# The expert layer's output products turned over: weights stationary, picked values moving

## The chip, the cores and the metric

The kernel runs on the 8 cores of one Trainium2 chip, each with two of the 16 sequences; the cores do not exchange anything. The time is the device time of the slowest core, in microseconds. Before the change it is 285.51 us (median of 3 runs, 284.92 to 285.63).

## The reference, cut to what matters

Each sequence of 256 tokens by 128 channels goes through six layers, each added to the stream x: a linear layer, an attention with a recurrence, the linear layer again, an expert layer, a gated linear attention, and the expert layer again. The change is in the expert layer, which thus runs four times on a core: run 0 and run 1 are the first expert layer of sequence 0 and of sequence 1, runs 2 and 3 the second.

```python
q = (x @ w_q).reshape(b, n, HEADS, DIM_HEAD).transpose(0, 2, 1, 3)
k = (x @ w_k).reshape(b, n, HEADS, DIM_HEAD).transpose(0, 2, 1, 3)
gates = sigmoid((x @ w_gate).reshape(b, n, HEADS, EXPERTS).transpose(0, 2, 1, 3))
gm = one_hot(argmax(gates, axis=-1), EXPERTS) * gates
values = einsum('bhne,ehdk,bnd->bhnk', gm, value_experts, x)
...                                    # causal softmax attention of q and k
out = einsum('bhij,bhjk->bhik', attn, values)
out = einsum('bhne,ehkd,bhnk->bhnd', gm, output_experts, out)
return out.sum(axis=1)                 # x = x + 0.5 * this
```

There are 8 heads of 64 and 8 experts. For every token and head one expert is picked. The last `einsum` with the sum over heads is what the change touches: for each head and expert, the attention's output of 64 channels, set to zero where that expert is not picked, times a 64x128 matrix, all summed into 256 tokens by 128 channels.

## The kernel before, in words

Every engine has a program of its own, written out by hand; they meet in semaphores. The order on each engine is set by tables of points (`GLA_AT`, `FRONT_AT` and others): a stage calls `beside.until(point)` and `following.until(point)` at its own points, and the work of another stage that is due there is issued. Beside run 0 stands the second sequence's attention, beside runs 1 and 2 the gated linear attention of sequence 0 and 1, beside run 3 nothing. `following` is the front of the next run (norm, gates, queries and keys), issued within the output stage of the run before.

A run of the expert layer (`moe_tensor`, `moe_scalar`, `moe_vector`, `moe_sync`) goes as follows.

- Scores of two heads at a time (`score_rows`, L1109 and L1111), their masked row maxima on VectorE (`largest`, L1305), exponentials on ScalarE (L1224). Between them TensorE computes all experts' values for 128 tokens at a time (`expert_values`, L1126 to L1128), and VectorE selects the picked ones (`select`, L1293). An expert product waits for the selection two before it.
- `turn_masks` (L1136): the one-hot masks of the picked experts are turned by two transposes into the accumulator bank; they go to HBM and come back spread over the partitions.
- Then the probabilities are turned, eight more expert values are computed and selected, and `weigh` (L1165) multiplies probabilities and values.
- The output stage: for g from 0 to 15 VectorE makes a picked tile (L1339), 128 rows (two heads of 64) by two experts by 256 tokens, in one of three buffers; TensorE multiplies it (`expert_outputs`, L1179). There the picked tile is the stationary operand, 128 tokens at a time, and the expert's 128x128 matrix moves. The sum of all 64 products of 128x128 lies in bank `acc` as tokens by channels, in its first half. VectorE then adds 0.5 times the sum to x in one instruction (L1344), which posts `x_done`.

`x_done` is waited for by the norm of the next layer (`ln_stats`, L164), by `turn_masks` and the third head's scores of the next run, which write to the same bank, and by the output's store for runs 2 and 3. VectorE's instruction L1344 stands in its queue ahead of all work of the next run. On TensorE the next run's first scores stand right behind the last output product, and the turned masks behind those.

In the order of the engines below, `moe_picked` and `all_turned_place` are the buffers of the picked tiles, `all_pack_moe_o` the experts' output matrices, `all_pack_ffn` holds the identity matrix, and `bank` is any bank of PSUM.

Of the kernel before, what the change touches and what calls it, by code (L numbers as in the profile page):

```python
# [932 lines left out]
def moe_stage(nc, k):  # L933
    s = Stage(nc, k, "moe")
    share_norm(s)

    free = k.mixer.first_probs[:].rearrange("p h t -> p (h t)")
    values = k.mixer.vaug[0][:].rearrange("p t h e -> p (t h e)")
    s.qT, s.kT = s.sb("qT", [P, PAIRS, T]), s.sb("kT", [P, PAIRS, T])
    s.probs = free[:, 0:EH * CAUSAL].rearrange("p (h t) -> p h t", t=CAUSAL)  # L940
    s.oT = free[:, EH * CAUSAL:EH * CAUSAL + PAIRS * T].rearrange("p (g t) -> p g t", t=T)
    s.probsT = k.turned_place[:, 0:EH * CAUSAL].rearrange("p (h t) -> p h t", t=CAUSAL)
    rest = k.turned_place[:, EH * CAUSAL:].rearrange("p (n j t) -> p n j t", j=2, t=T)
    s.picked = [rest[:, 0], rest[:, 1], s.sb("picked", [P, 2, T])[:]]
    s.values = values.rearrange("p (t h e) -> p t h e", t=TILES, h=EH)
    s.n_high = s.sb("n_high", [P, B, T], F32R)
    s.n_low = s.sb("n_low", [P, B, T], F32R)
    s.gates = s.sb("gates", [P, TILES * EH, NE])
    s.ranked = s.sb("ranked", [P, TILES * EH, NE])
    s.best = s.sb("best", [P, TILES * EH])  # L950
    s.top_gate = s.sb("top_gate", [P, TILES * EH])
    s.onehot = s.sb("onehot", [P, TILES, EH, NE])
    s.minus_max = s.sb("minus_max", [P, EH, TILES])
    s.sums = s.sb("sums", [P, TILES * EH])
    s.masksT = s.sb("masksT", [EH * NE, T], BF16)
    s.coefsT = s.sb("coefsT", [TILES * EH, P])
    s.masks = s.sb("masks", [P, PAIRS, NE, T], BF16)
    s.coefs = s.sb("coefs", [P, PAIRS, T])
    s.masks_out = nc.dram_tensor("masks_out", (EH * NE, T), BF16, kind="Internal").ap()
    s.coefs_out = nc.dram_tensor("coefs_out", (EH, T), F32, kind="Internal").ap()  # L960
    s.coef = s.sb("coef", [P, TILES * EH])
    (s.coef_ready, s.nT_ready, s.q_psum, s.q_ready, s.k_psum, s.k_ready, s.logits_psum, s.gate_exp_ready,
     s.onehot_ready, s.rows_ready, s.max_done, s.experts_ready, s.selected, s.exp_done, s.probs_turned, s.probsT_ready,
     s.o_ready, s.oT_ready, s.picked_ready, s.picked_used, s.x_done, s.low_ready, s.masks_turned, s.masksT_ready,
     s.coefs_turned, s.coefsT_ready, s.masks_stored, s.coefs_stored, s.masks_loaded, *s.coefs_loaded) = s.sems(
        "coef_ready", "nT_ready", "q_psum", "q_ready", "k_psum", "k_ready", "logits_psum", "gate_exp_ready",
        "onehot_ready", "rows_ready", "max_done", "experts_ready", "selected", "exp_done", "probs_turned", "probsT_ready",
        "o_ready", "oT_ready", "picked_ready", "picked_used", "x_done", "low_ready", "masks_turned", "masksT_ready",
        "coefs_turned", "coefsT_ready", "masks_stored", "coefs_stored", "masks_loaded", "coefs_loaded", "other_coefs_loaded")
    return s  # L970
# [113 lines left out]
def moe_tensor(pe, k, s, r, beside, following):  # L1084
# [29 lines left out]
    def expert_values(j):  # L1114
# [12 lines left out]
        pe.matmul(out, high, k.experts_low[:, e, :], start=False, stop=False)  # L1127
        pe.matmul(out, low, k.experts_high[:, e, :], start=False, stop=True).then_inc(s.experts_ready, 1)  # L1128

    def turn_masks():  # L1130

        pe.wait_ge(s.onehot_ready, r + 1)
        if r:
            pe.wait_ge(s.x_done, r)
        for t in range(TILES):
            ins = pe.transpose(s_banks[2][0:EH * NE, t * P:(t + 1) * P], s.onehot[:, t].rearrange("p h e -> p (h e)"), w["ident"])  # L1136
        ins.then_inc(s.masks_turned, 1)
# [33 lines left out]
    def expert_outputs(g):  # L1171
# [3 lines left out]
        pe.wait_ge(s.picked_ready, of(r, g + 1, SPREADS))  # L1175
        p, e = g // (NE // 2), 2 * (g % (NE // 2))
        for j in range(2):
            for t in range(TILES):
                ins = pe.matmul(acc[:, t * C:(t + 1) * C], s.picked[g % 3][:, j, t * P:(t + 1) * P], w["moe_o"][:, p, e + j, :],  # L1179
                                start=(g == 0 and j == 0 and t == 0), stop=(g == SPREADS - 1 and j == 1), skip_group_check=True)  # L1180
        ins.then_inc(s.picked_used, 1)

    beside.until(AT_START)
    for p in range(PAIRS):
# [1 line left out]
            pe.wait_ge(s.masksT_ready, r + 1)  # L1186
        score_rows(p)
        if p == 0:
            if r == 0:
                expert_values(0)  # L1190
            turn_masks()
        beside.until(AT_HEAD + 2 * p - 0.5)
        for h in (2 * p, 2 * p + 1):
            if r or h:
                expert_values(h)
            beside.until(AT_HEAD + h)
    for h in range(EH):
# [9 lines left out]
    for g in range(SPREADS):  # L1207
        expert_outputs(g)
        beside.until(AT_OUT + g)
        following.until(AT_OUT + g)  # L1210


def moe_scalar(act, k, s, r, beside, following):
# [29 lines left out]
    for g in range(SPREADS):  # L1243
        beside.until(AT_OUT + g)
        following.until(AT_OUT + g)


def moe_pool(beside, following):
# [34 lines left out]
def moe_vector(dve, chain, k, s, r, beside, following):  # L1283
# [42 lines left out]
    for g in range(SPREADS):  # L1326
# [13 lines left out]
                          s.oT[:, p, :].unsqueeze(1).broadcast_to([P, 2, T]), ALU.mult).then_inc(s.picked_ready, 1)  # L1340
        beside.until(AT_OUT + g)
        following.until(AT_OUT + g)
    dve.wait_ge(s.picked_used, of(r, SPREADS, SPREADS))
    dve.scalar_tensor_tensor(flat(seq(k, n)), acc[:, 0:TILES * C], 0.5, flat(seq(k, n)), ALU.mult, ALU.add).then_inc(s.x_done, 1)  # L1344

# [428 lines left out]
```

## Time and profile before

| what | value |
|---|---|
| median of 3 runs | 285.51 us |
| the profiled execution's own time | 285.16 us |
| its span on core 3, the slowest | 283.4 us |
| spans of the 8 cores | 280.8 to 283.4 us |
| TensorE busy | 260.3 us, 92% of the span |
| VectorE busy | 210.0 us, 74% |
| ScalarE busy | 126.3 us, 45% |
| GpSimd busy | 56.4 us, 20% |
| chain that ended last | TensorE 59%, VectorE 24%, issue 6%, ScalarE 5%, GpSimd 3% |

The span runs from the first to the last instruction on a core; the rest of the profiled execution's time lies around it. The chain of waits is followed back from the last instruction, at each step to what released it or to the instruction before it on its engine. Matmuls are pipelined: a row's duration is longer than the distance to the next one, so what a stream of them costs is read from the distance of their starts, or from the chain, which cuts each at the start of the next. A product of two f32 operands appears as two instructions, a transpose as one.

### The profile page before, as it was taken

To read this page: it belongs to the slowest core of one execution; us is meant where nothing else is said; L and a number is where in the kernel's file an instruction comes from. 1 tells how busy PE (TensorE), PEld (TensorE's weight loads), DVE (VectorE), ACT (ScalarE), POOL (GpSimd) and SP (SyncE) were. 2 spreads that over 40 slices of the span, in tenths; PEclk is the share of its full clock that TensorE was granted. 3 is DMA by queue.
4 is the path that set the end of the run, shared out by engine and by line. 5 is a ranking of instruction groups with operands and counts; after the bars stand their busy time and mean duration, and the time that the engine had idled before them with its cause. 6 is when DMAs were issued, how large, how long until landed. Compare 5 with 4: busy or idle time off the path is not lost.

```text
span 283.4 us, 5184 instructions; the slowest of 8 cores (280.8 to 283.4 us)
## 1 busy us (share of the span) xinstructions
PE 260.3 (92%) x1942; PEld 198.8 (70%) x1942; DVE 210.0 (74%) x522; ACT 126.3 (45%) x360; POOL 56.4 (20%) x55
## 2 busy tenths in 40 slices
PE   8889989999989999999986998999869989999996
PEld 6577775457855567988664687886646879767795
DVE  2659779938776448867789777686996876797773
ACT  2154466831678962032793420427835113387000
POOL 4403034993100002110013313100134121000000
PEclk9799999999999999999999799999997999999999
DMA  6996000000009230000750100007511000084100
GB/s 159 321 340 217 2 0 0 3 0 2 0 11 220 76 75 0 2 0 2 164 139 33 45 0 2 0 8 166 130 26 54 0 2 0 24 197 127 53 0 19
DMA packets 7561, 18.57 MB, mean 66 GB/s; under 512 B 1072, under 2 KB 4592, under 8 KB 7280
## 3 DMA queue, kind: packets, MB, share of 16 engines
q1 hardware_dynamic: 7536, 18.24, 24.4%
q8 instruction: 15, 0.25, 0.4%
q14 instruction: 10, 0.08, 0.1%
HBM read 17.81 MB, written 0.43 MB: 64 GB/s over the span
## 4 chain that ended last, share of the span: by engine, by line
PE 59%; DVE 24%; issue 6%; ACT 5%; POOL 3%; DMA 1%; POOLq 0%; DVEq 0%; ACTq 0%
PE bank L1179 15%; PE bank L1126 5%; PE bank L191 4%; PE bank L1127 4%; PE bank L1128 4%; DVE all_states L476 4%; DVE mixer_vaug L1293 4%; PE bank L818 3%; PE bank L1152 3%; PE bank L802 2%; DVE all_turned_place L1339 2%; PE bank L982 2%; PE bank L1165 2%; DVE all_stats L164 2%; PE bank L495 2%
## 5 line engine op out<-in xcount | busy, mean ns | idle before, releaser
L1293 DVE COPY_PREDICATED mixer_vaug<-moe_onehot,bank 128x512 f32<-128x512 uint32 x64 | 45.1, 728 | 17.1 <-PE bank L1128 16.9
L1179 PE MATMUL bank<-all_pack_moe_o,all_turned_place 128*128 128x128 f32 x352 | 44.7, 278 | 1.4 <-DVE all_turned_place L1339 0.8
L1179 PEld LDWEIGHTS bank<-all_pack_moe_o,all_turned_place 128*128 128x128 f32 x352 | 41.5, 192 | 3.4 <-DVE all_turned_place L1339 1.7
L191 PE MATMUL bank<-all_clock_rows 128*128 128x256 bf16 x284 | 39.4, 287 | 1.1 <-POOL all_clock_rows L239 1.1
L1126 PE MATMUL bank<-all_experts_high,moe_n_high 128*128 128x512 f32 x64 | 30.9, 483 | 7.6 <-DVE mixer_vaug L1293 7.5
L1339 DVE TENSOR_TENSOR all_turned_place<-moe_masks,mixer_probs 128x512 f32<-128x512 bf16 x44 | 31.5, 738 | 8.7 <-PE bank L1179 8.3
L191 PEld LDWEIGHTS bank<-all_clock_rows 128*128 128x128 bf16 x284 | 27.6, 103 | 9.9 <-issue 3.3
L1233 ACT ACTIVATE all_turned_place<-bank,moe_top_gate 128x256 f32<-128x256 f32 x64 | 23.4, 417 | 21.9 <-PE bank L1152 21.7
L1224 ACT ACTIVATE mixer_probs<-mixer_probs,moe_minus_max 128x128 f32<-128x128 f32 x64 | 28.3, 443 | 5.1 <-DVE moe_minus_max L1305 5.0
L476 DVE TENSOR_TENSOR_SCAN all_states<-all_decay,all_states 128x256 f32<-128x256 f32 x32 | 28.2, 920 | 0.5
L1127 PE MATMUL bank<-all_low_moe_v,moe_n_high 128*128 128x512 f32 x64 | 25.9, 405 | 0.0
L1128 PE MATMUL bank<-all_experts_high,moe_n_low 128*128 128x512 f32 x64 | 25.9, 405 | 0.0
L174 POOL TENSOR_TENSOR all_rstd<-all_var_eps,all_minus_half 128x2 f32<-128x2 f32 x12 | 9.5, 791 | 82.5 <-DVE all_var_eps L169 82.4
L1305 DVE CUSTOM_DVE_ANT_0 mixer_probs<-bank,all_pack_moe_masks 128x128 f32<-128x128 f32 x64 | 19.0, 353 | 4.9 <-PE bank L1111 4.5
L1126 PEld LDWEIGHTS bank<-all_experts_high,moe_n_high 128*128 128x128 f32 x64 | 12.5, 195 | 14.4 <-DVE mixer_vaug L1293 11.2
L1179 PE MATMUL bank<-all_pack_moe_o,moe_picked 128*128 128x128 f32 x160 | 21.7, 278 | 0.7 <-DVE moe_picked L1339 0.7
L485 POOL TENSOR_TENSOR all_prod<-all_states,all_qT 128x1024 f32<-128x1024 f32 x6 | 14.2, 2369 | 36.6 <-DVE all_states L476 36.6
L1179 PEld LDWEIGHTS bank<-all_pack_moe_o,moe_picked 128*128 128x128 f32 x160 | 19.5, 192 | 1.2 <-DVE moe_picked L1339 1.2
L1152 PE MATMUL bank<-all_pack_ffn,mixer_probs 128*128 128x128 f32 x96 | 17.0, 288 | 0.0
L1152 PEld LDWEIGHTS bank<-all_pack_ffn,mixer_probs 128*128 128x128 f32 x96 | 12.1, 147 | 5.5 <-issue 2.4
L1339 DVE TENSOR_TENSOR moe_picked<-moe_masks,mixer_probs 128x512 f32<-128x512 bf16 x20 | 13.8, 688 | 2.6 <-PE bank L1179 2.3
L1128 PEld LDWEIGHTS bank<-all_experts_high,moe_n_low 128*128 128x128 f32 x64 | 12.5, 195 | 2.9
(212 smaller groups left out, 433.9 us busy)
## 6 DMA issues: line engine op xcount, KB each, us to landing
moe_masks<-masks_out SPq DMA_DIRECT2D x32, 256.0 KB, 6.1
all_pack_moe_v<-in_moe_v SPq DMA_DIRECT2D x1, 2048.0 KB, 16.1
all_pack_moe_o<-in_moe_o SPq DMA_DIRECT2D x1, 2048.0 KB, 22.2
moe_coefs<-coefs_out SPq DMA_DIRECT2D x16, 128.0 KB, 3.2
all_pack_mix_back<-in_mix_back SPq DMA_DIRECT2D x1, 640.0 KB, 8.9
all_pack_moe_front<-in_moe_front SPq DMA_DIRECT2D x1, 608.0 KB, 10.4
all_pack_mix_front<-in_mix_front SPq DMA_DIRECT2D x1, 581.5 KB, 7.8
all_pack_gla<-in_gla SPq DMA_DIRECT2D x1, 520.5 KB, 22.6
```

The costliest lines, as they stand in the source:

```text
L191: pe.matmul(k.bank[bank][:, T:2 * T], k.clock_rows[:, 0:P], k.clock_rows[:], start=fresh, stop=True, skip_group_check=True)
L476: dve.tensor_tensor_scan(s.M[:, e, :], s.decay[:, n, :], s.kv[:, e, :], 0.0, ALU.mult, ALU.add).then_inc(s.scan_done, 1)
L1126: pe.matmul(out, high, k.experts_high[:, e, :], start=True, stop=False)
L1127: pe.matmul(out, high, k.experts_low[:, e, :], start=False, stop=False)
L1128: pe.matmul(out, low, k.experts_high[:, e, :], start=False, stop=True).then_inc(s.experts_ready, 1)
L1152: ins = pe.transpose(s_banks[h % 2][:, b * P:(b + 1) * P], s.probs[:, h, b * P:(b + 1) * P], w["ident"])
L1179: ins = pe.matmul(acc[:, t * C:(t + 1) * C], s.picked[g % 3][:, j, t * P:(t + 1) * P], w["moe_o"][:, p, e + j, :], start=(g == 0 and j == ...
L1224: ins = act.activation(s.probs[:, h, at], s.probs[:, h, at], ACT.Exp, scale=-1.0, bias=s.minus_max[:, h, t:t + 1], accum_out=s.sums[:, t * ...
L1233: ins = act.activation(s.probsT[:, h, at], s_banks[h % 2][:, at], ACT.Copy, scale=s.top_gate[:, t * EH + h:t * EH + h + 1])
L1293: dve.copy_predicated(s.values[:, t, :, :], s.onehot[:, t, :, e:e + 1].bitcast(U32).broadcast_to([P, EH, EK]), e_banks[j % 2][:, :].rearra ...
L1305: ins = dve.tensor_tensor_reduce(s.probs[:, h, at], s_banks[h % 3][:, at], k.w["mask_rows"][:, at], -1.0, -MASKED, ALU.add, ALU.min, s.min ...
L1339: dve.tensor_tensor(s.picked[g % 3], s.masks[:, p, e:e + 2, :], s.oT[:, p, :].unsqueeze(1).broadcast_to([P, 2, T]), ALU.mult).then_inc(s.p ...
```

## The change

The experts' matrices become the stationary operand, and the picked tile moves, with all 256 tokens at once: two products of 256 columns for each g where there were four of 128. The sum then lies as channels by tokens. At the end of a run ScalarE copies it to a new buffer `sumT` and halves it; TensorE turns it by two transposes into the second half of the bank; VectorE adds that to x. One semaphore, `sum_copied_or_turned`, counts both steps. The transposes of runs 0 to 2 are issued behind the first scores of the next run, those of run 3 at the very end. In the runs after the first, the first expert's values are now issued between them and the turned masks.

```diff
     s.coef = s.sb("coef", [P, TILES * EH])
+    s.sumT = s.sb("sumT", [C, T])
+    (s.sum_copied_or_turned,) = s.sems("sum_copied_or_turned")
...
+    def turn_sum(done):
+
+        pe.wait_ge(s.sum_copied_or_turned, 2 * done - 1)
+        for t in range(TILES):
+            ins = pe.transpose(acc[:, T + t * P:T + (t + 1) * P], s.sumT[:, t * P:(t + 1) * P], w["ident"])
+        ins.then_inc(s.sum_copied_or_turned, 1)
+
     def turn_masks():
...
         for j in range(2):
-            for t in range(TILES):
-                ins = pe.matmul(acc[:, t * C:(t + 1) * C], s.picked[g % 3][:, j, t * P:(t + 1) * P], w["moe_o"][:, p, e + j, :],
-                                start=(g == 0 and j == 0 and t == 0), stop=(g == SPREADS - 1 and j == 1), skip_group_check=True)
+            ins = pe.matmul(acc[:, 0:T], w["moe_o"][:, p, e + j, :], s.picked[g % 3][:, j, :],
+                            start=(g == 0 and j == 0), stop=(g == SPREADS - 1 and j == 1))
         ins.then_inc(s.picked_used, 1)
...
         if p == 0:
-            if r == 0:
-                expert_values(0)
+            if r:
+                turn_sum(r)
+            expert_values(0)
             turn_masks()
         beside.until(AT_HEAD + 2 * p - 0.5)
         for h in (2 * p, 2 * p + 1):
-            if r or h:
+            if h:
                 expert_values(h)
...
         following.until(AT_OUT + g)
+    if r == MOE_RUNS - 1:
+        turn_sum(MOE_RUNS)
...
+    act.wait_ge(s.picked_used, of(r, SPREADS, SPREADS))
+    act.activation(s.sumT[:], s_banks[2][:, 0:T], ACT.Copy, scale=0.5).then_inc(s.sum_copied_or_turned, 1)
...
-    dve.wait_ge(s.picked_used, of(r, SPREADS, SPREADS))
-    dve.scalar_tensor_tensor(flat(seq(k, n)), acc[:, 0:TILES * C], 0.5, flat(seq(k, n)), ALU.mult, ALU.add).then_inc(s.x_done, 1)
+    dve.wait_ge(s.sum_copied_or_turned, 2 * r + 2)
+    dve.tensor_tensor(flat(seq(k, n)), acc[:, T:T + TILES * C], flat(seq(k, n)), ALU.add).then_inc(s.x_done, 1)
```

TensorE at the first turn, from the last output products of run 0 on, before:

```order
L1179 MATMUL bank<-all_pack_moe_o,moe_picked 128x128 x4
L1179 MATMUL bank<-all_pack_moe_o,all_turned_place 128x128 x4
L1109 MATMUL bank<-moe_kT,moe_qT 128x128 x2
L1111 MATMUL bank<-moe_kT,moe_qT 128x256 x2
L1136 MATMUL bank<-all_pack_ffn,moe_onehot 64x128 x2
L1126 MATMUL bank<-all_experts_high,moe_n_high 128x512
L1127 MATMUL bank<-all_low_moe_v,moe_n_high 128x512
L1128 MATMUL bank<-all_experts_high,moe_n_low 128x512
```

And now, in the same place (lines are two to nine further down):

```order
L1187 MATMUL bank<-moe_picked,all_pack_moe_o 128x256 x2
L1187 MATMUL bank<-all_turned_place,all_pack_moe_o 128x256 x2
L1111 MATMUL bank<-moe_kT,moe_qT 128x128 x2
L1113 MATMUL bank<-moe_kT,moe_qT 128x256 x2
L1136 MATMUL bank<-all_pack_ffn,moe_sumT 128x128 x2
L1128 MATMUL bank<-all_experts_high,moe_n_high 128x512
L1129 MATMUL bank<-all_low_moe_v,moe_n_high 128x512
L1130 MATMUL bank<-all_experts_high,moe_n_low 128x512
L1145 MATMUL bank<-all_pack_ffn,moe_onehot 64x128 x2
```

The sum's transposes stand where the masks' stood, and those have moved behind the first three products of the experts' values.

ScalarE at the same turn, from the keys of run 1 on, with what each instruction waits for, before:

```order
L1025 ACTIVATE moe_kT<-bank 128x512 [waits moe_k_psum] x2
L1219 ACTIVATE moe_masksT<-bank 64x256 [waits moe_masks_stored,moe_masks_turned]
L1224 ACTIVATE mixer_probs,moe_sums<-mixer_probs,moe_minus_max 128x128 [waits moe_max_done]
L1224 ACTIVATE mixer_probs,moe_sums<-mixer_probs,moe_minus_max 128x256
...
L1240 ACTIVATE moe_coefsT<-bank 16x128 [waits moe_coefs_stored,moe_coefs_turned]
```

And now:

```order
L1027 ACTIVATE moe_kT<-bank 128x512 [waits moe_k_psum] x2
L1258 ACTIVATE moe_sumT<-bank 128x256 [waits moe_picked_used]
L1230 ACTIVATE moe_masksT<-bank 64x256 [waits moe_masks_stored,moe_masks_turned]
L1235 ACTIVATE mixer_probs,moe_sums<-mixer_probs,moe_minus_max 128x128 [waits moe_max_done]
L1235 ACTIVATE mixer_probs,moe_sums<-mixer_probs,moe_minus_max 128x256
```

The copy of the sum is put between the next run's keys and its masks; nothing else changes place on ScalarE, and VectorE's instructions keep their order.

## Rows read from the trace of the kernel before

**Rows 1.** The page: granted clock in 40 slices (tenths); the chain by line.
```profile
PEclk9799999999999999999999799999997999999999
...
PE bank L1179 15%; PE bank L1126 5%; PE bank L191 4%; PE bank L1127 4%; PE bank L1128 4%; DVE all_states L476 4%; DVE mixer_vaug L1293 4%; PE bank L818 3%; PE bank L1152 3%; PE bank L802 2%; DVE all_turned_place L1339 2%; PE bank L982 2%; PE bank L1165 2%; DVE all_stats L164 2%; PE bank L495 2%
```
**Rows 2.** The page's groups: line, engine, out<-in, count, busy us, mean ns.
```profile
L1179 PE MATMUL bank<-all_pack_moe_o,all_turned_place 128*128 128x128 f32 x352 | 44.7, 278 | 1.4 <-DVE all_turned_place L1339 0.8
L1179 PEld LDWEIGHTS bank<-all_pack_moe_o,all_turned_place 128*128 128x128 f32 x352 | 41.5, 192 | 3.4 <-DVE all_turned_place L1339 1.7
...
L1179 PE MATMUL bank<-all_pack_moe_o,moe_picked 128*128 128x128 f32 x160 | 21.7, 278 | 0.7 <-DVE moe_picked L1339 0.7
```
**Rows 3.** The chain in order of time, end of run 3: start us, us.
```profile
266.00 14.62 PE bank L1179 x128
...
280.64 0.42 DVE all_x L1344
```
**Rows 4.** The chain, output stage of run 0.
```profile
115.92 5.36 PE bank L1179 x48
122.44 1.07 POOL moe_n_low L1050
125.23 0.89 PE bank L1179 x8
127.55 4.50 PE bank L1179 x40
```
**Rows 5.** The timeline, first and second turn: start, duration, engine, [idle before, releaser].
```profile
132.07 0.42 DVE L1344 SCALAR_TENSOR_TENSOR all_x<-bank,all_x 128x256 f32<-128x256 f32 x1 [0.73 <-PE bank L1179]
132.82 0.41 PE L1136 MATMUL bank<-all_pack_ffn,moe_onehot 128*64 128x128 f32 x2
140.04 0.29 DVE L1305 CUSTOM_DVE_ANT_0 mixer_probs<-bank,all_pack_moe_masks 128x128 f32<-128x128 f32 x1 [1.25 <-PE bank L1111]
...
187.84 0.42 DVE L1344 SCALAR_TENSOR_TENSOR all_x<-bank,all_x 128x256 f32<-128x256 f32 x1 [0.73 <-PE bank L1179]
```
**Rows 6.** The chain, behind the first turn.
```profile
135.20 0.65 DVE mixer_vaug L1293
...
135.90 0.50 PE bank L1126
```
**Rows 7.** Groups by line and shape: L599.
```profile
L599 PE MATMUL bank<-all_pack_mix_back,all_z_relu 128*128 128x256 f32 x8 | 2.2, 392 | 0.0
```
**Rows 8.** The chain, from 58 to 72 us.
```profile
59.16 0.39 ACT mixer_oT L852
59.55 0.04 issue
...
60.69 0.86 PE bank L599 x4
...
71.15 0.45 PE bank L198 x2
```
**Rows 9.** The timeline, third turn and the first half of run 3.
```profile
244.37 0.41 PE L1136 MATMUL bank<-all_pack_ffn,moe_onehot 128*64 128x128 f32 x2
244.61 0.29 DVE L1305 CUSTOM_DVE_ANT_0 mixer_probs<-bank,all_pack_moe_masks 128x128 f32<-128x128 f32 x1 [0.56 <-PE bank L1111]
253.05 1.35 DVE L1293 COPY_PREDICATED mixer_vaug<-moe_onehot,bank 128x512 f32<-128x512 uint32 x2
253.83 0.50 PE L1126 MATMUL bank<-all_experts_high,moe_n_high 128*128 128x512 f32 x1
```
**Rows 10.** The chain: one f32r product of 256 columns, two picked tiles.
```profile
127.32 0.12 PE bank L983
...
168.40 1.20 DVE all_turned_place L1339 x2
```
**Rows 11.** Spans and mean granted clock of the cores.
```profile
core 3: 283.4 us, clock 0.982
core 5: 280.8 us, clock 0.994
```

## The prediction

> **What bounds the kernel now.** I read the page first, then its groups by line, the chain of waits in order of time, and last the timeline at the places where one run of the expert layer passes into the next (the turns). On the page the reader is to see that the line that the change turns over, L1179, is the largest part of the chain that ended last, 15% of the span [rows 1]. In the groups it is 352 and 160 instructions [rows 2]: 512 in all, 128 in each of the four runs. One product of 128x128 is two of these instructions, so a pair of experts (two experts by two token tiles) is 8, and a run has 16 pairs. The chain shows that two kinds of stretch have to be kept apart. In run 3 the output products stand on it without a break: 128 instructions in 14.62 us, and VectorE's sum starts 0.02 us behind them [rows 3]. In run 0 (runs 1 and 2 end alike) the next run's queries and keys wait in the middle of the stage for GpSimd (L1050, 1.07 us on the chain), and behind that comes what TensorE alone sets: one pair and then 40 instructions in 4.50 us [rows 4]. At the first two turns the chain goes on through VectorE: from the sum (L1344) at 132.07 through the layer norm and the row maxima to the first selection at 135.20, and only from there back to TensorE [rows 5, 6].
>
> **What the turned products save.** 48 instructions of 128 moving columns take 5.36 us in the chain [rows 4], 0.112 us each, so a pair costs 8 x 0.112 = 0.893 us. The nearest row for the new form is L599: f32, 128x128 stationary, 256 moving columns [rows 7]; four of its instructions take 0.86 us in the chain [rows 8], 0.215 us each. A pair is then 4 x 0.215 = 0.860 us. The saving is 0.033 us a pair: as many columns stream as before, only the fixed part of each instruction goes. Run 3 has 16 pairs; the first two are finished before VectorE has the third tile, so I count 14: 0.46 us. In each of runs 0 to 2 the six pairs behind GpSimd's wait count: 3 x 6 x 0.033 = 0.59 us. Ahead of that wait run 0 has about four pairs that decide when VectorE gets to the next norm, runs 1 and 2 one each; the rest waits for VectorE or GpSimd anyway: 6 x 0.033 = 0.20 us. Together 1.25 us. With nothing ahead of the wait it is 1.05, with all 64 pairs 2.1.
>
> In the Trainium skill, "TensorE: Matmul & The Clock Gate", section "Back-to-back issue gap", a sustained stream of weight loads and matmuls is put at about 81 ns a matmul for 128 columns and 131 ns for 512, so that fewer and longer matmuls gain far more than I count. As an estimate between these two figures 256 columns would take some 98 ns, 0.6 of two short ones, and the last run's 14.62 us would become about 9. The trace does not agree: L599's 215 ns are 1.9 times L1179's 112 ns [rows 4, 8]. The rule is kept as the second rival, priced from rows.
>
> **What the change adds at the end.** The sum now lies as channels by tokens: ScalarE copies it out, TensorE turns it back by two transposes, VectorE adds. For the add I take the old one's 0.42 us [rows 3], as it passes over the same 128x256 elements. Between the last product and the add stand now a ScalarE copy of 128x256 out of a PSUM bank, 0.39 us; 0.04 us from there to TensorE; two transposes of 128x128 on an idle TensorE, 0.45 us as in L198 [rows 8]; and a step of 0.02 us to VectorE as now [rows 3]. That is 0.90 us at the end of run 3, where nothing lies beside it and only the output's store follows. I hold 0.8 to 1.1 for it.
>
> **What it adds at the turns from run 0 to 1 and from 1 to 2.** Here the sum's transposes stand on TensorE behind the next run's first scores (L1109, L1111). ScalarE's copy would be through at 132.07 + 0.39 = 132.46, and the scores hold TensorE until 132.82, where the masks' transposes (L1136) start now [rows 5]. The scores hide the copy, which costs nothing here; with its 0.04 us to TensorE it would let the transposes start at 132.50, so without that cover the turn would be 0.32 us shorter, not longer. The sum's transposes take the masks' place: 132.82 + 0.41 + 0.02 = 133.25 is the start of VectorE's add, now 132.07 [rows 5], 1.18 us later. Queued behind the waiting add is everything on VectorE: the norm's statistics (for which GpSimd's power, the turned norm and so the whole linear attention wait), the row maxima (for which ScalarE's exponentials wait) and the selections (for which TensorE waits). On the chain they follow each other up to the first selection at 135.20, and 0.05 us after that TensorE's third expert product starts [rows 6]. TensorE has its slack on the other side: it has two expert products done by then and waits for the selection. So I let the 1.18 us through whole, at both turns (the second one's sum stands at 187.84, with the same 0.73 us of idle time in front [rows 5]): 2.36 us. Bounds at each: 0.25 us if only two more transposes on TensorE count, and 1.3 if the masks' transposes, now behind the first expert product, hold up something as well. They need the add finished, at 133.25 + 0.42 = 133.67, which is about when that expert product ends; the mask loads that hang on them are needed only in the next output stage.
>
> **The turn from run 2 to 3.** No norm follows there: VectorE goes from the sum straight to the row maxima, and now waits 0.56 us in between for the scores [rows 9]. Counted as above its add starts at 244.37 + 0.41 + 0.02 = 244.80 and ends at 245.22; the maxima start about 245.26 for 244.61, 0.65 us later, and the rest of the delay goes into that wait. TensorE itself gets two transposes more, 0.25 us. From there VectorE runs without a gap to its last pair of selections at 253.05, whose first half ends near 253.72, and the next expert product starts at 253.83 [rows 9]. VectorE's delay therefore reaches TensorE nearly whole: I take 0.60; bounds 0.25 (TensorE sets the pace) and 1.18 (nothing is absorbed).
>
> **Sum.** Against the profiled execution's own 285.16 us (span 283.4): -1.25 + 2 x 1.18 + 0.60 + 0.90 = +2.6, so 287.8. The median of the runs shown is 285.51, 0.35 above that execution, which would make 288.1; I say 288.0. With the bounds the sum lies between -2.1 + 0.5 + 0.25 + 0.8 = -0.55 and -1.05 + 2.6 + 1.18 + 1.1 = +3.8 us, or 284.6 to 289.3 from the two starting points.
>
> **Rivals.** First, the delay is swallowed. VectorE idles 1.25 us at 140.04, behind the first turn, waiting for TensorE's scores [rows 5]; if that is slack and TensorE's own queue sets the pace, only 0.25 us counts at each of three turns: -1.25 + 0.75 + 0.90 = +0.4, 285.6 to 285.9, no change. Against it: TensorE's work in front of 140.04 is released by the selection, which comes after the sum [rows 6], so that wait moves along.
>
> Second, faster. If not the streaming of columns but the change of weights held each L1179 instruction, the long form could run at the spacing of the other 128x256 products, 0.12 us as in L983 [rows 10]. VectorE's tiles, 0.60 us each in the chain (L1339) [rows 10], would bind next: in run 3 sixteen of them and two products with the coefficients of the same size, 10.8 for 14.62 us; in the five last pairs of each other run 3.0 for 4.50. That is -3.8 - 4.5 = -8.3, with the 3.86 us added -4.4, or 280.8 to 281.1 at its far end. It decides where 38 counted pairs save 3.86 us, at 0.198 us an instruction; a few hundredths below that it is clearly faster. For it: a weight load lasts 192 ns, longer than the 112 ns between matmuls [rows 2, 4]. Against it: L599 has such loads too and takes 0.215 us [rows 8]. The skill's rule cited above is this rival.
>
> Third, slower still. Behind each of the first two turns TensorE stands idle for some 0.6 us more, and the granted clock may drop there to 1.2 GHz for a while. Core 5, with the highest mean clock, is 2.6 us shorter than core 3 [rows 11]; core 3 has three slices with a lowered clock [rows 1], so if core 5 is spared two of them, one costs some 1.3 us. Two new ones would make 288.0 + 2.6 = 290.6. Against it: the slices of the turns are at full clock now, with TensorE's gaps that are already there [rows 1].
>
> **How the numbers follow.** The forecast has 0.74, the swallowed delay 0.13, faster 0.05, slower still 0.08. A measurement of this kernel cannot tell about 0.3%, 0.86 us, from no change: faster is below 284.65, slower above 286.4. The forecast's own range, 286.6 to 289.3, lies above, so faster has 0.05, the same 0.13, slower 0.74 + 0.08 = 0.82. The range that holds the time 8 times in 10 reaches down into the swallowed case, to 285.7, and up to 289.6; it leaves out the faster case, half of the swallowed one and the slowest, 0.19.
>
> **What would show it right or wrong.** In the new profile the output products start 0.215 us apart, and run 3's piece is 14.1 to 14.2 us long. VectorE's add starts some 1.2 us behind the last product at the first two turns and 0.9 us at the end. The sum's transposes follow the scores at once at the turns and wait for ScalarE only at the end. From the sum to the first selection VectorE has no new gap; its wait for the scores at the third turn is gone. Wrong would be a spacing well under 0.2 us, an output stage of run 1 that begins no later than now, or a lowered clock behind a turn.

## The result: slower by 1.4%, 3.6 us

The changed kernel takes 288.86 us (median of 4 runs, 288.67 to 289.99), the kernel before 285.22 us beside it (4 runs, 284.80 to 285.63). The ratio is 1.0139, with a 95% interval of 1.0120 to 1.0159. The profiled execution took 288.67 us; its slowest core is core 1 with 286.9 us. In e2, e5 and e7 below one to three executions ran in a slower state, some cores' clock being lowered throughout, and these are left out of their medians and of all ratios.

**What the change did in its own places.** The page's group of the output products, to be read against [rows 2], with the same columns:

```profile
L1187 PE MATMUL bank<-all_turned_place,all_pack_moe_o 128*128 128x256 f32 x176 | 43.7, 386 | 1.4 <-DVE all_turned_place L1352 1.1
```

This group has half as many instructions as before, each 386 ns long instead of 278, and TensorE stands idle 1.1 us in front of it where VectorE's picked tile is late, for 0.8 us before. The chain of waits in order of time (start us, us, what), from the start of run 0's output stage to the first expert product that waits for a selection in run 1, and then the end of run 3; it answers to [rows 3, 4, 6]:

```profile
108.56 0.70 DVE mixer_probs L1344
...
123.31 0.86 PE bank L1187 x4
...
125.60 4.42 PE bank L1187 x20
...
131.29 0.44 DVE all_x L1357
...
134.41 0.65 DVE mixer_vaug L1306
135.11 0.50 PE bank L1128
...
269.02 14.21 PE bank L1187 x64
283.69 0.45 PE bank L1136 x2
```

A pair costs 0.86 us for 0.89. The 20 instructions behind GpSimd's wait take 4.42 for 4.50, run 3's 64 take 14.21 for 14.62. From the end of the products (125.60 + 4.42 = 130.02) to VectorE's add there are 1.27 us, where there were 0.02; the add, the norm and the first selection follow as before, and TensorE's third expert product starts 0.05 us behind the selection (134.41 + 0.65 to 135.11). The end of run 3 in the timeline (start, duration, engine, [idle before, releaser]):

```profile
282.19 1.03 PE L1187 MATMUL bank<-all_turned_place,all_pack_moe_o 128*128 128x256 f32 x4
283.25 0.39 ACT L1258 ACTIVATE moe_sumT<-bank 128x256 f32<-128x256 f32 x1 [17.74 <-PE bank L1187]
283.69 0.44 PE L1136 MATMUL bank<-all_pack_ffn,moe_sumT 128*128 128x128 f32 x2 [0.47 <-ACT moe_sumT L1258]
284.17 0.42 DVE L1357 TENSOR_TENSOR all_x<-bank,all_x 128x256 f32<-128x256 f32 x1 [2.81 <-PE bank L1136]
```

The copy starts 0.02 us behind the products (269.02 + 14.21 = 283.23), the transposes 0.05 us behind the copy, and the add at 284.17: 0.94 us behind the last product, 0.92 more than before.

**What moved elsewhere.** Spans and mean granted clock of cores of the changed kernel, against [rows 11]:

```profile
core 1: 286.9 us, clock 0.976
...
core 7: 283.5 us, clock 0.994
```

Cores 1, 2 and 6 stand at 0.976, which no core did before, where the slowest had 0.982. Where the clock is lower is seen in a table by stretch (us; busy us of each engine with its instructions; PEclk, the granted clock; DMA share; GB/s), first core 3 of before, then cores 1 and 7 of the changed kernel:

```profile
core 3: us, PE busy (x) PEld busy (x) DVE busy (x) ACT busy (x) POOL busy (x), PEclk, DMA share, GB/s
153.00:164.00 11.00, 8.71 (x58) 5.72 (x57) 8.09 (x11) 4.59 (x13) 4.25 (x4) 0.84 0.18 49
208.00:222.00 14.00, 11.55 (x80) 7.39 (x81) 10.70 (x16) 5.35 (x16) 5.67 (x4) 0.88 0.16 40
```
```profile
core 1: us, PE busy (x) PEld busy (x) DVE busy (x) ACT busy (x) POOL busy (x), PEclk, DMA share, GB/s
153.00:164.00 11.00, 8.92 (x47) 5.68 (x49) 7.31 (x11) 3.95 (x12) 3.12 (x3) 0.69 0.15 48
208.00:222.00 14.00, 11.27 (x61) 7.28 (x61) 10.40 (x15) 5.47 (x17) 5.10 (x3) 0.76 0.14 40
...
core 7: us, PE busy (x) PEld busy (x) DVE busy (x) ACT busy (x) POOL busy (x), PEclk, DMA share, GB/s
153.00:164.00 11.00, 8.62 (x72) 5.49 (x71) 8.85 (x14) 4.59 (x13) 4.37 (x4) 1.00 0.20 48
208.00:222.00 14.00, 11.64 (x80) 7.88 (x79) 10.67 (x15) 4.96 (x14) 5.05 (x4) 0.88 0.13 39
```

In the middle of runs 1 and 2 the clock is at 1.2 GHz for a while (granted 0.50 from 155 to 161 us on core 1). Against core 3 of before, core 1 of the changed kernel has a longer such stretch both times; core 7 has none the first time and the same the second. At that place TensorE waits for VectorE's selections, in both kernels (timeline, core 3 of before, core 1 of the changed kernel):

```profile
155.86 0.50 PE L1126 MATMUL bank<-all_experts_high,moe_n_high 128*128 128x512 f32 x1 [2.29 <-DVE mixer_vaug L1293]
```
```profile
155.08 0.79 PE L1128 MATMUL bank<-all_experts_high,moe_n_high 128*128 128x512 f32 x1 [2.29 <-DVE mixer_vaug L1306]
```

The wait is as long as it was; only the clock differs (0.79 us for the first instruction behind it, 0.50 before). The moment at which it falls is another, too (same columns, other stretches; first core 3 of before, then core 1 of the changed kernel):

```profile
150.00:157.00 7.00, 4.32 (x30) 2.95 (x29) 6.91 (x10) 2.47 (x7) 2.37 (x1) 1.00 0.23 62
157.00:164.00 7.00, 7.00 (x50) 4.83 (x44) 4.12 (x6) 3.85 (x11) 3.19 (x3) 0.76 0.07 17
```
```profile
153.00:156.00 3.00, 0.92 (x2) 0.82 (x3) 3.00 (x5) 0.57 (x2) 0.28 (x1) 0.76 0.42 133
```

On core 3 the clock is full until 157, more than 1 us behind the wait's end at 155.86. On core 1 it is down already in the stretch to 156; a table in steps of half a microsecond puts its fall at about 154.6 us, before the wait ends at 155.08.

**The same difference by stages.** Two instructions of VectorE cut each run: the first product with the coefficients at the start of the output stage, and the sum's add. The distance from the one to the other is the output stage; from the add to the next run's first coefficient product is the rest. The output stage of run 0 in the changed kernel, for example, is 131.29 - 108.56 = 22.73 us by the chain above; before, the add at 132.07 [rows 5] belongs to this start on core 3:

```profile
110.40 0.70 DVE mixer_probs L1331
```

From their starts in the traces, in us; in the output stages all cores of a kernel agree within 0.02:

| stage | before | changed | difference |
|---|---|---|---|
| output stage, run 0 | 21.67 | 22.72 | +1.05 |
| output stage, runs 1 and 2 | 23.50 each | 24.60 each | +1.10 each |
| output stage, run 3 | 16.21 | 16.70 | +0.49 |
| add of run 2 to run 3's output stage | 20.80 (core 7: 21.18) | 19.90 | -0.90 |
| add of run 0 to run 1's, of run 1 to run 2's | 31.1 or 32.2 or 33.6 | 31.1 or 32.2 or 33.5 | by the core's clock |

Without the last line that is +2.84 us. The last line has three values in both kernels: 31.1 without a lowered clock, 32.2 to 32.4 with the short stretch, 33.3 to 33.7 with the long one. So a short stretch costs some 1.2 us, a long one some 2.4. Core 3 of before had two short ones (32.27, 32.29), core 1 of the changed kernel two long ones (33.53, 33.52): +2.49. Core 3 had besides reached the output stage of run 0 late, at 110.40 us for core 1's 108.56: -1.84. It has a stretch of lowered clock near the start as well, 0.73 from 8 to 14 us, where core 1 of the changed kernel has 1.00; so this term, too, is at least in part the clock. Together 2.84 + 2.49 - 1.84 = +3.49, and the two spans are 286.9 - 283.4 = 3.5 apart.

### The profile page after: what moved, and what is told of

Read it like the earlier page. It is cut to its first block, busy times and chain, and to the rows that moved or that the text cites. A ratio compares the mean times of both kernels' runs of the same rounds, so it can differ in the third digit from the quotient of the medians.

```text
span 286.9 us, 4692 instructions; the slowest of 8 cores (283.5 to 286.9 us)
## 1 busy us (share of the span) xinstructions
PE 261.8 (91%) x1694; PEld 188.4 (66%) x1694; DVE 209.8 (73%) x522; ACT 128.1 (45%) x364; POOL 56.4 (20%) x55
## 4 chain that ended last, share of the span: by engine, by line
PE 61%; DVE 24%; issue 6%; ACT 5%; POOL 3%; POOLq 0%; DVEq 0%; ACTq 0%
PE bank L1187 14%; PE bank L1128 5%; PE bank L191 5%; PE bank L1129 4%; PE bank L1130 4%; DVE all_states L476 4%; DVE mixer_vaug L1306 4%; PE bank L1161 3%; PE bank L818 3%; PE bank L802 2%; DVE all_turned_place L1352 2%; PE bank L984 2%; PE bank L495 2%; PE bank L1113 2%; PE bank L1174 2%
## 5 line engine op out<-in xcount | busy, mean ns | idle before, releaser
L1187 PE MATMUL bank<-all_turned_place,all_pack_moe_o 128*128 128x256 f32 x176 | 43.7, 386 | 1.4 <-DVE all_turned_place L1352 1.1
L1128 PE MATMUL bank<-all_experts_high,moe_n_high 128*128 128x512 f32 x64 | 32.1, 501 | 7.9 <-DVE mixer_vaug L1306 7.7
L191 PE MATMUL bank<-all_clock_rows 128*128 128x256 bf16 x284 | 38.2, 281 | 1.1 <-POOL all_clock_rows L239 1.1
L1187 PEld LDWEIGHTS bank<-all_turned_place,all_pack_moe_o 128*128 128x128 f32 x176 | 31.9, 190 | 8.4 <-DVE all_turned_place L1352 3.2
L191 PEld LDWEIGHTS bank<-all_clock_rows 128*128 128x128 bf16 x284 | 27.0, 101 | 9.3 <-issue 3.3
L1129 PE MATMUL bank<-all_low_moe_v,moe_n_high 128*128 128x512 f32 x64 | 26.5, 413 | 0.0
L1128 PEld LDWEIGHTS bank<-all_experts_high,moe_n_high 128*128 128x128 f32 x64 | 12.8, 200 | 14.5 <-DVE mixer_vaug L1306 12.1
L1187 PE MATMUL bank<-moe_picked,all_pack_moe_o 128*128 128x256 f32 x80 | 21.2, 387 | 0.8 <-DVE moe_picked L1352 0.8
L485 POOL TENSOR_TENSOR all_prod<-all_states,all_qT 128x1024 f32<-128x1024 f32 x6 | 14.2, 2369 | 35.5 <-DVE all_states L476 35.5
L1187 PEld LDWEIGHTS bank<-moe_picked,all_pack_moe_o 128*128 128x128 f32 x80 | 14.3, 189 | 4.1 <-DVE moe_picked L1352 2.6
```

The lines of the kernel that those rows point to most:

```text
L191: pe.matmul(k.bank[bank][:, T:2 * T], k.clock_rows[:, 0:P], k.clock_rows[:], start=fresh, stop=True, skip_group_check=True)
L1128: pe.matmul(out, high, k.experts_high[:, e, :], start=True, stop=False)
L1187: ins = pe.matmul(acc[:, 0:T], w["moe_o"][:, p, e + j, :], s.picked[g % 3][:, j, :], start=(g == 0 and j == 0), stop=(g == SPREADS - 1 and ...
```

## The experiments

**One half of the change at a time.** The first kernel has the long products alone, the second the turning alone.

```diff
# e1_products_only, from the kernel before
-            for t in range(TILES):
-                ins = pe.matmul(acc[:, t * C:(t + 1) * C], s.picked[g % 3][:, j, t * P:(t + 1) * P], w["moe_o"][:, p, e + j, :],
...
+            ins = pe.matmul(acc[:, 0:T], w["moe_o"][:, p, e + j, :], s.picked[g % 3][:, j, :],
+                            start=(g == 0 and j == 0), stop=(g == SPREADS - 1 and j == 1))
# e2_turning_only: the same lines turned back, from the changed kernel
```

> The kernel before with the long products alone: matrices stationary, 256 columns moving, and VectorE adds the sum as it lies, so the output lacks the turning back. Theory (the saving is the fixed part of each instruction, the loss is the turning back): 1.25 us less than before, about 284.0, spacing 0.215 us and run 3's piece 14.2 us long. Rival (the long products themselves cost the time): 286 or more.

Measured: 284.41 us (283.16 to 285.96) for 285.04 of the kernel before on the same chip, ratio 0.9974 (0.9953 to 0.9995). The output stages are 21.50, 23.38, 23.38 and 15.79 us: 0.17, 0.12, 0.12 and 0.42 less than before, 0.83 in all. The long products are a gain, and a smaller one than forecast. The stages carry this; the medians, 0.6 us apart, have the lowered clock in them as well.

> The changed kernel with the old products, so that ScalarE's copy, the two transposes of the sum and the moved add are there alone; the output is wrong in its layout, since a sum already by tokens is turned. Theory: 2 x 1.18 + 0.60 + 0.90 = 3.9 us more than before, 289.1, and up to 1 us more where a core's half-clock stretches grow. Rival (the long products cost the time): 286 or less.

Measured: 290.63 us (289.92 to 291.44), ratio 1.0203 (1.0178 to 1.0228), 5.6 us above the kernel before: more than expected. The output stages are 22.90, 24.73, 24.73 and 17.12, so the turning delays the add by 1.23 us at each turn and by 0.91 at the end, near the forecast. With the third turn's way to run 3, shorter by 0.90, that is 3.7 us. The rest goes with the clock: in its profiled execution core 0 has 288.3 us at 0.976, with both stretches long (33.49 and 33.48).

**The clock kept in both kernels.** To take the lowered clock out of the comparison, TensorE multiplies zeros into an unused part of the bank in two waits of runs 1 and 2, the one with 2.29 us among them and one of 1.0 us ahead of it.

```diff
# e3_after_kept_clock from the changed kernel, e4_before_kept_clock from the kernel before
+        if r in (1, 2) and h in (1, 4):
+            if h == 4:
+                pe.wait_ge(s.coefsT_ready, r + 1)
+            for _ in range(10 if h == 1 else 20):
+                pe.matmul(acc[:, CAUSAL:CAUSAL + P], k.clock_rows[:, 0:P], k.clock_rows[:, 0:P], start=True, stop=True,
+                          skip_group_check=True)
```

> The changed kernel with 10 and 20 idle-time matmuls of 128 columns on zeros in TensorE's two long waits of runs 1 and 2 (1.0 and 2.3 us, released by VectorE's selections). Theory (of the 3.6 us about 1 is half-clock time on the slowest cores, 0.976 for 0.982): the mean clock is 0.99 or more on all cores and the time falls by 2.5 to 3.5 us, to about 285.3 to 286.3. Rival (the clock follows the wait and costs nothing on the path): no change from 288.9.

> The kernel before with the same 10 and 20 matmuls in the same waits. Theory: the half-clock stretches behind the two waits go, the slowest core comes near core 5 of the profile of before (280.8 us), the time is 282.4 to 283.4, and the changed kernel with the same matmuls stands 2.6 us above it, as forecast. Rival: no change from 285.2, and the distance between the two stays 3.6 us.

Measured: the changed kernel 285.11 us (284.85 to 285.71), the kernel before 282.52 (282.19 to 286.08, median of 10); ratios to the kernel before 1.0010 (1.0000 to 1.0020) and 0.9921 (0.9894 to 0.9948). The wait and the stretch behind it, in e3:

```profile
154.02 1.28 PE L1212 MATMUL bank<-all_clock_rows 128*128 128x128 bf16 x20
156.48 0.50 PE L1128 MATMUL bank<-all_experts_high,moe_n_high 128*128 128x512 f32 x1 [1.18 <-DVE mixer_vaug L1312]
...
153.00:164.00 11.00, 9.73 (x87) 6.72 (x89) 8.86 (x13) 4.87 (x15) 5.43 (x4) 1.00 0.20 50
```

The wait is cut from 2.29 to 1.18 us, the clock stays at 2.4 GHz, and on every core the time from add to output stage is 31.0 and 31.1 us in both kernels. That is what core 5 of before, which has no lowered clock there, takes without the zeros (31.05 and 31.12): they change the clock and nothing else on this way. So the delay of the add passes through whole at the first two turns: nothing between add and output stage gives any of it back. The change costs 285.11 - 282.52 = 2.6 us without the lowered clock, for 3.6 with it, so about 1.0 us of the loss is the clock. The output stages and the way to run 3 add up to some 2.8 here too; in the profiled executions the slowest core of e4 reached run 0's output stage 0.4 us later than that of e3 (110.34 and 109.97 us), ahead of all that was changed. And e4 is faster than both kernels.

**The halves again, with the clock kept.** e6 is e4 with the edit of e1, e7 is e3 with that of e2. These two, and e8 and e5 below, ran on another chip than e3 and e4. The kernel before took 285.52 us there for 285.04, so distances between medians of the two chips are good to about 0.5 us, and the output stages have to carry what is finer.

> The kernel before with the kept clock and the long products alone, the sum added as it lies (the turning back is left out). Theory: 1.0 to 1.25 us less than the kernel before with the kept clock (282.5), 281.3 to 281.5. Rival (the first figure of 0.6 us, without the kept clock, is all they save): 281.9.

> The changed kernel with the kept clock and the old products: copy, transposes and moved add alone (the output's layout is wrong, as a sum by tokens is turned). Theory (most of the 6 us without the kept clock is half-clock time): 3.9 us more than the kernel before with the kept clock (282.5), 286.4. Rival (the turning costs more on the path than forecast): 287.5 or more.

Measured: e6 281.70 us (281.33 to 283.09), ratio 0.9863 (0.9825 to 0.9901), 0.82 below e4 and between the two expectations. e7 286.51 us, ratio 1.0025 (1.0011 to 1.0039), 4.0 above e4. The output stages are those of e1 and e2 to about 0.02 us, but for run 3 of e7, which is longer on some cores (18.02 for 17.12 us on core 1, where VectorE waits 0.80 us for the coefficients' DMA). In e6 the way from run 2's add to run 3's output stage is longer on six cores, up to 21.75 us for 20.80. That its median still lies 0.82 below e4's, as the stages have it, is in part luck: its slowest core reached run 0's output stage 1.2 us earlier than e4's. Both halves do to the output stages with the clock kept what they do without; what e2 had too much was the clock.

**The end alone.** e8 is e4 with products and turning changed in run 3 only.

```diff
+            if r == MOE_RUNS - 1:
+                ins = pe.matmul(acc[:, 0:T], w["moe_o"][:, p, e + j, :], s.picked[g % 3][:, j, :],
+                                start=(g == 0 and j == 0), stop=(g == SPREADS - 1 and j == 1))
+                continue
...
+    if r == MOE_RUNS - 1:
+        turn_sum(MOE_RUNS)
```

> The kernel before with the kept clock, with the changed form (long products, copy, transposes at the very end) in run 3 alone. Theory: -0.46 + 0.90 = +0.4 us against 282.5, so 282.9 to 283.0. Rival (no loss without the turns): 282.5 or less.

Measured: 283.00 us (282.80 to 283.43), ratio 0.9901 (0.9880 to 0.9923). That is 0.5 above e4, but the two ratios do not differ clearly (0.9921 with 0.9894 to 0.9948), so the times alone do not show the loss. The stages do: run 3's output stage goes from 16.21 to 16.70 us (17.27 to 17.33 on three cores). At the end the turning costs more than the products save.

**The transposes ahead of the scores.** e5 is e3 with the sum's transposes issued first, so that TensorE waits for ScalarE's copy.

```diff
+        if p == 0 and r:
+            turn_sum(r)
         score_rows(p)
...
-            if r:
-                turn_sum(r)
```

> The changed kernel with the kept clock, and at the turns the sum's transposes ahead of the next run's first scores. Theory (at the turns the scores hide ScalarE's copy and set the start of the transposes): VectorE's add starts about 0.3 us earlier at each of the first two turns, the third turn loses about 0.15 as its scores start later; 0.3 to 0.6 us less than the changed kernel with the kept clock (285.1), 284.6. Rival (TensorE's queue sets the pace behind the turns, so scores that start later cost more): 285.5 or more.

Measured: 285.07 us (284.94 to 286.28), ratio 0.9995 (0.9976 to 1.0015), for e3's 285.11: no gain, where one was expected. The add is 0.32 us earlier at each turn (output stages 22.40, 24.28, 24.28), as the prediction's arithmetic on the copy's cover says. But the way from run 2's add to run 3's output stage is 0.95 us longer, 20.87 for 19.92. The chain there, in e5:

```profile
236.87 4.43 PE bank L1187 x20
...
241.33 0.39 ACT moe_sumT L1264
...
241.77 0.44 PE bank L1136 x2
242.20 0.42 PE bank L1111 x4
242.63 0.43 PE bank L1113 x4
243.06 0.43 PE bank L1128
...
252.53 0.50 PE bank L1128
```

and in the changed kernel itself:

```profile
241.86 4.43 PE bank L1187 x20
246.29 0.42 PE bank L1111 x4
246.71 0.43 PE bank L1113 x4
247.14 0.37 PE bank L1136 x2
247.51 0.24 PE bank L1128
...
248.21 0.29 PE bank L1145 x2
...
256.87 0.50 PE bank L1128
```

From the last output product to the expert product at the end of this piece it is TensorE alone in the changed kernel, 256.87 - 246.29 = 10.58 us, and no VectorE stands in between. In e5 it is 252.53 - 241.30 = 11.23, 0.65 more: TensorE's own wait for the copy (241.30 to 241.77) and a longer step behind the scores (L1128, 0.43 for 0.24). At this turn TensorE sets the pace, and an earlier add is of no use. So the first two turns gain 0.32 us each, and the third loses 0.95 - 0.32 = 0.63, which is as much. By these figures, transposes ahead of the scores at the first two turns alone would gain some 0.6 us; no run tests it.

**A delay and nothing else.** e9 and e10 leave the kernel before as it is, but for three additions of VectorE into a spare buffer ahead of the sum's add, at the second turn and at the first. They lengthen the output stage by 1.38 us there (23.50 to 24.88, 21.67 to 23.05).

```diff
# e9_delay_second_turn: r == 1; e10_delay_first_turn: r == 0
+    if r == 1:
+        for i in range(3):
+            chain.link(dve.tensor_tensor(s.spare[:], flat(seq(k, n)), flat(seq(k, n)), ALU.add))
```

> The kernel before, with three plain adds of x to itself into a spare buffer ahead of VectorE's sum at the second turn (a delay of some 1.25 us between the two long waits of runs 1 and 2, nothing else). Theory A (the longer half-clock stretches come from the time between the two waits): the slowest cores get 0.976 with both stretches long, 285.2 + 1.25 + 1.2 = 287.7. Theory B (they come from what TensorE does in the changed form): clocks as before, 286.4.

> The kernel before with the same three adds at the first turn, ahead of both waits, so that the time between them stays. Theory A: clocks as before (lowest 0.982), 285.2 + 1.25 = 286.4. Theory B: the same. If this one shows 0.976 with both stretches long as well, theory A falls.

Measured: e9 286.87 us (285.02 to 287.12), e10 287.26 (286.90 to 287.69), the kernel before 284.78 beside them; ratios 1.0054 (1.0032 to 1.0076) and 1.0087 (1.0070 to 1.0103). A delay of 1.38 us thus costs 2.1 and 2.5 us by the medians. The times of e9 fall into two groups, though: 7 of 10 at 286.8 to 287.1 us, where the slowest core has a mean clock of 0.982, and 3 at 285.0 to 285.3, where no core is below 0.988. In the profiled executions the slowest core of each has one long stretch and one short, where core 3 of before had two short ones; that is 1.2 us more. In e10 the long one is not tied to one place: core 1 has it first and the short one second, core 0 the other way round (PEclk column):

```profile
core 0: us, PE busy (x) PEld busy (x) DVE busy (x) ACT busy (x) POOL busy (x), PEclk, DMA share, GB/s
153.00:164.00 11.00, 8.35 (x47) 5.05 (x47) 9.17 (x13) 4.24 (x13) 4.63 (x2) 0.84 0.20 50
208.00:222.00 14.00, 11.28 (x63) 7.30 (x63) 9.96 (x14) 5.41 (x17) 5.38 (x3) 0.76 0.13 40
...
core 1: us, PE busy (x) PEld busy (x) DVE busy (x) ACT busy (x) POOL busy (x), PEclk, DMA share, GB/s
153.00:164.00 11.00, 8.71 (x42) 5.30 (x40) 7.76 (x11) 3.23 (x10) 3.48 (x2) 0.69 0.18 49
208.00:222.00 14.00, 11.29 (x78) 7.32 (x78) 10.74 (x16) 5.89 (x18) 6.12 (x4) 0.88 0.13 40
```

In the profiled execution of neither does a core have both long ones, as cores 1, 2 and 6 of the changed kernel do. (Core 0 of e10 is at 0.976 by a long one, a short one and one near the start, 0.74 from 8 to 14 us.) So the time between the two waits, which e9 lengthens as the change does, does not by itself make both long: theory A falls. Nor is it shown that a later add as such makes long stretches more frequent: 2 of 16 waits (8 cores, two runs) have one before and 6 in the changed kernel, 7 in e10, but 2 in e9, and 4 in e1, where the add comes earlier. What does go with the length is the moment at which the clock falls. Of the 80 such waits in these five profiled executions 9 have no lowered clock. At 21 the clock falls 0.3 to 1.0 us ahead of the wait's end, and these are the 21 long stretches. At the other 50 it falls between 0.1 us ahead of the end and 1.8 us behind it, and these are short. A delay of the add moves the wait and may so change the side on which it falls, but no run does this on purpose. What sets the moment, and so why three cores of the changed kernel have the long stretch twice, stays open.

**More of the same cover.** e11 is e4 with more zeros multiplied at the start (43 instead of 37, and 4 ahead of the first linear layer), e12 is e4 once more.

> The kernel before with the kept clock and ten more matmuls on zeros in TensorE's waits of the first 10 us. If the half-clock stretch near 11 us, which some cores still have (0.993), is what is left, all cores come to 1.0 and the slowest one loses up to 1 us: 281.7 to 282.3. If it costs nothing on the path, 282.5 as without them.

> The kernel before with the kept clock once more, beside the one with the first 10 us filled: 282.5, 0.99 of before.

Measured: e11 282.75 us (282.57 to 282.99), e12 282.50 (282.04 to 282.74), ratios 0.9928 and 0.9917. On all cores of e11 the clock is 1.000, and the start gives nothing more, where 0.2 to 0.8 us was one expectation. e4 is confirmed: the kernel before with its clock kept, 0.992 of it, is the fastest of these kernels that still computes the reference.

## Why the prediction was right, and where not

The forecast was 288.0 us and slower, the time is 288.86. The change was to add 2.6 us and added 3.6. Its parts, from the output stages and the experiments:

| step | forecast | measured |
|---|---|---|
| products, run 3 | -0.46 | -0.42 (e1, e6) |
| products, runs 0 to 2 | -0.79 | -0.41 (e1, e6) |
| turns 0 to 1 and 1 to 2 | +1.18 each | +1.23 each (e2, e7; whole by e3 and e4) |
| turn 2 to 3 | +0.60 | +0.33 (1.23 - 0.90) |
| end | +0.90 | +0.91 (e2, e7) |
| sum | +2.6 | +2.9 |
| lowered clock | 0 | +0.65 between the two slowest cores (2.49 - 1.84), about 1.0 by e3 and e4 |

- **What each product costs: right.** The spacing inside a pair is 0.215 us (0.86 for 4), forecast 0.215 from L599, and run 3's piece is 14.21 us, forecast 14.1 to 14.2. By the Trainium skill ("TensorE: Matmul & The Clock Gate", section "Back-to-back issue gap") long matmuls in a stream should have gained far more than that. The trace goes against it: 14.21 us for run 3's 64 instructions.
- **How many pairs count: wrong, the largest miss.** Behind GpSimd's wait six pairs were counted at 0.033 us, 0.20 a run. The chain gives 0.03 + 0.08 = 0.11 in run 0. The last picked tile is now late: in the changed kernel's timeline ahead of the first turn TensorE's weight loads stand idle for VectorE ahead of the last pair, where before they ran on without a gap. e1 has the same idle time, 0.24 us, so it comes with the long products and not with the turning.

```profile
128.15 0.69 DVE L1352 TENSOR_TENSOR all_turned_place<-moe_masks,mixer_probs 128x512 f32<-128x512 bf16 x1
...
128.89 0.73 PEld L1187 LDWEIGHTS bank<-all_turned_place,all_pack_moe_o 128*128 128x128 f32 x4 [0.24 <-DVE all_turned_place L1352]
```

  So in this piece VectorE's other work between the tiles, not TensorE, had the last word for one pair, with 5 x 0.03 us less on TensorE's side. Runs 1 and 2 save 0.12 us each in the whole stage, where 0.23 was counted.
- **The first two turns: right in place and size.** 1.23 us for 1.18, also without the lowered clock. The chain goes from the add through norm and selection to TensorE as forecast, and e3 against e4 show that nothing of it is given back.
- **The third turn: the wrong engine.** The prediction let VectorE's delay reach TensorE nearly whole, since VectorE had no gap; 0.33 got through. The bound that it named for "TensorE sets the pace", 0.25, was nearer. The chain of before could have told: from the first scores behind the turn to the expert product at 253.83 it stands on TensorE alone, without a piece of VectorE.

```profile
243.58 0.42 PE bank L1109 x4
244.00 0.43 PE bank L1111 x4
244.44 0.34 PE bank L1136 x2
...
253.83 0.50 PE bank L1126
```

  That is 253.83 - 243.58 = 10.25 us, now 10.58: the sum's transposes (0.37) come in, the masks' take 0.29 for 0.34. VectorE was busy all the time, but its work was done before TensorE needed it. Its own wait for the scores at this turn is gone, as forecast.
- **The end: right**, 0.91 for 0.90, each of the four pieces within 0.02 us.
- **The clock.** The third rival put new stretches of lowered clock behind the turns. There are none: the granted clock is 1.00 on every core at all three turns (128 to 150, 186 to 205 and 242 to 262 us). The stretches that were there, at the 2.29 us waits of runs 1 and 2, got longer on the slowest cores; the prediction left them as they were, at nothing in its sum, and gave no reason for it. This is the term that it lacked, about 1.0 us by e3 and e4. The other misses nearly cancel (products +0.4, first two turns +0.1, third turn -0.3), which is luck. So is it that e3 and e4 lie 2.6 us apart, the very sum of the forecast: two of its terms were wrong, and the stages add up to some 2.8. The long ones are those where the clock falls before the wait ends; what sets that moment in the changed kernel is not shown.
- **The first two rivals fell.** The delay was not swallowed, as the wait at 140.04 moved along with the selection (it ends at 139.26 on core 1 now and is 1.27 us long), and the products are not held by weight loads: with half as many of them, 64 in run 3 for 128, the piece is shorter by 0.41 us of 14.62 only.

## What to carry to other kernels

Fewer and longer f32 matmuls save only the fixed part of each, here 0.03 us on 0.89; a turned result that must be turned back pays a copy, two transposes and three steps between engines, 0.9 to 1.2 us, at every place where the sum stands on the path. Whether a delay on a busy engine counts is read from the chain behind it, piece by piece, not from whether that engine has a gap. Before a small change is judged, look at the granted clock by stretch: two waits of TensorE that lower it cost the kernel before 2.5 us, as much as the whole change, and filling them with useless matmuls was the better change here.

## What the runs showed of the hardware

- With waits of TensorE of 2.29 to 2.36 us comes a stretch at 1.2 GHz on most cores but not on all: at 14 of 16 such waits in the profiled execution of the kernel before, and at 14 of 16 in that of the changed one (core 7: 1.00 behind the first). It comes in two lengths, which cost some 1.2 and 2.4 us; which one a core gets varies between cores of one execution. In five profiled executions the long one came wherever the clock fell 0.3 us or more before the wait ended, and nowhere else (21 of 80 waits).
- With 10 and 20 matmuls of zeros in the waits of runs 1 and 2 the stretch does not come: 2.5 us less for the kernel before (285.04 to 282.52), 3.8 for the changed one (288.86 to 285.11).
- Steps between engines in the chain are short: 0.02 to 0.03 us from TensorE to ScalarE or VectorE, 0.04 to 0.05 us from ScalarE or VectorE to TensorE.
